# Second attention of a four-layer ViT tower: scores by row group, the softmax on ScalarE, V between the rotations

**Trace summary.** The page is one execution under the profiler, slowest core; times in us unless marked ns, Lnnn a source line. Parts: engine busy times, 40 slices in busy tenths (PEclk is TensorE's granted clock), DMA queues, the critical chain, the costliest instruction groups (busy, mean ns, idle before and its releaser), DMA issues.

```text
span 931.0 us, 14966 instructions
## 1 busy us (share of the span) xinstructions
PE 773.6 (83%) x5997; PEld 673.1 (72%) x5997; DVE 495.1 (53%) x950; ACT 371.6 (40%) x724; POOL 341.9 (37%) x299
## 2 busy tenths in 40 slices
PE   4875586977889999999957789877999999998547
PEld 3543265654689999999945478657999999996434
DVE  0254458976463333343366464447465665644774
ACT  0121229723235655555410455533444444422220
POOL 0520010896154444444115554445343344401440
PEclk9885788998979999999979999978999999998757
DMA  9400040000004242221050000000423113000000
GB/s 374 161 0 1 1 180 1 0 1 1 0 1 181 75 193 92 91 92 46 1 203 0 1 2 1 1 1 1 168 72 134 68 69 108 30 1 1 3 3 24
DMA packets 11701, 55.43 MB, mean 60 GB/s; under 512 B 2451, under 2 KB 3429, under 8 KB 7537
## 3 DMA queue, kind: packets, MB, share of 16 engines
q1 hardware_dynamic: 11632, 54.49, 15.6%
HBM read 53.90 MB, written 0.58 MB: 59 GB/s over the span
## 4 chain that ended last, share of the span: by engine, by line
PE 62%; DVE 18%; POOL 8%; ACT 5%; issue 3%; DMA 2%; SPq 1%; ACTq 0%; DVEq 0%; POOLq 0%
PE PS L447 59%; POOL bc L1031 4%; POOL bc L1030 2%; DVE bc L1755 2%; DMA ring<-ws_dram 1%; PE PS L457 1%; DMA bc<-w_tok_dram 1%; DVE xn L1474 1%; POOL bc L1061 1%; DVE st L1428 1%; DVE xn L1444 1%; DVE xT L1478 1%; PE PS L632 1%; POOL rstd L986 1%; DVE bc L1771 1%
## 5 line engine op out<-in xcount | busy, mean ns | idle before, releaser
L447 PE MATMUL PS<-bc_r 128*128 128x272 f32 x1568 | 313.8, 292 | 11.4 <-DVE w_in L1840 6.2
L447 PEld LDWEIGHTS PS<-bc_r 128*128 128x128 f32 x1568 | 255.4, 192 | 14.3 <-POOL ring_r L1078 5.8
L447 PE MATMUL PS<-bc_r,ring_r 128*128 128x272 f32 x784 | 227.4, 292 | 0.0
L447 PE MATMUL PS<-bc 32*32 32x68 f32 (+11 forms) x1686 | 139.1, 322 | 49.8 <-DVE bc L1933 14.6
L447 PEld LDWEIGHTS PS<-bc 17*32 17x32 f32 (+8 forms) x1686 | 95.8, 147 | 84.6 <-DVE bc L1933 16.3
L447 PEld LDWEIGHTS PS<-bc_r,ring_r 128*128 128x128 f32 x784 | 150.5, 192 | 0.0
L1041 POOL TENSOR_TENSOR ring_r<-ring,bc_r 128x512 fp32r<-128x512 f32 x64 | 85.7, 1343 | 109.4 <-ACT bc_r L1256 108.4
L1078 POOL TENSOR_TENSOR ring_r<-ring,bc_r 128x768 fp32r<-128x768 f32 x44 | 83.4, 1899 | 109.6 <-ACT bc_r L1351 108.4
L1717 DVE TENSOR_TENSOR bc_r<-w_in,bc_r 128x544 fp32r<-128x544 f32 x64 | 51.2, 801 | 123.4 <-ACT bc_r L1278 123.2
L447 PE MATMUL PS<-ring_r,bc_r 128*128 128x272 f32 x512 | 100.8, 292 | 0.8 <-issue 0.6
L986 POOL TENSOR_TENSOR rstd<-var,cst 119x3 f32<-119x3 f32 (+1 forms) x18 | 15.0, 850 | 216.2 <-DVE var L1435 216.2
(11 more groups left out here) (258 smaller groups left out, 1042.4 us busy)
## 6 DMA issues: line engine op xcount, KB each, us to landing
ring<-ws_dram SPq DMA_DIRECT2D x11, 1536.0 KB, 6.6
ring<-ws_dram SPq DMA_DIRECT2D x16, 1024.0 KB, 4.8
bc<-w_cat_dram SPq DMA_DIRECT2D x1, 3080.0 KB, 16.8
bc<-weight_row SPq DMA_DIRECT2D x8, 272.0 KB, 5.4
bc<-w_o_dram SPq DMA_DIRECT2D x2, 1024.0 KB, 14.0
ring<-w_all_dram SPq DMA_DIRECT2D x8, 256.0 KB, 5.1
bc<-patches_dram SPq DMA_DIRECT2D x1, 1632.0 KB
w_in<-w_in_dram SPq DMA_DIRECT2D x1, 1024.0 KB, 6.0
```

Of the source, the lines that this page charges most:

```text
L447: return nc.tensor.matmul(dst, lhsT, rhs, start=start, stop=stop)
```

**Old kernel.**

| what | value |
|---|---|
| profiled execution, own time | 932.87 us |
| its span, granted TensorE clock (mean) | 931.0 us, 0.907 |
| TensorE, VectorE, ScalarE, GpSimd busy | 773.6, 495.1, 371.6, 341.9 us |
| first to last score addition on VectorE (20 units) | 529.0 to 600.1 us |
| ScalarE in a unit of 119 rows: mask, exponential, copy of the transposes, copy of the products | 1.09, 0.60, 0.55, 0.36 us |
| VectorE in such a unit: mask and maximum, sum, reciprocal | 0.65, 0.65, 0.64, 0.18 us |
| ScalarE in the first attention: one exponential of 119x119 with bias and sum, then the read of the sum | 0.39, 0.19 us |
| TensorE in the second layer's feed-forward: waits for VectorE's weighting of the sums (6), for the routing weights (1) | 4.3, 2.3 us |

**Computes.**

```python
h = (x - mu) * jax.lax.rsqrt(var + LN_EPS) * ln_scale + ln_bias
c_q = h @ w_down_q.T                      # 256 -> 128
c_kv = h @ w_down_kv.T
q = (c_q @ w_up_q.T).reshape(b, s, H, DH).transpose(0, 2, 1, 3)
k = (c_kv @ w_up_k.T).reshape(b, s, H, DH).transpose(0, 2, 1, 3)
v = (c_kv @ w_up_v.T).reshape(b, s, H, DH).transpose(0, 2, 1, 3)
q = _apply_rope_subspace(q, DR)
k = _apply_rope_subspace(k, DR)
scale = 1.0 / np.sqrt(DH).astype(np.float32)
scores = jnp.einsum('bhqd,bhkd->bhqk', q, k) * scale
attn = jax.nn.softmax(scores, axis=-1)
out = jnp.einsum('bhqk,bhkd->bhqd', attn, v)
out = out.transpose(0, 2, 1, 3).reshape(b, s, H * DH)
out = out @ w_out.T + residual
```

**Patch.** Second attention: the two layer norms take one set of statistics (the second variance is worked out from the first), and the normalized rows that feed the transposes are written first. The rotation goes in 16 half steps over three pairs of banks, and from the fifth on each is followed by one product of V. The mask of q is gone: the scores of four heads are four products on 32 rows each, in four banks, and each waits until VectorE has read the unit before. GpSimd's subtraction is gone: VectorE scales the maximum by -0.125, and ScalarE takes four exponentials per unit, one per head, with that as bias and the sum written with it. ScalarE's copies now stand ahead of the exponentials in an iteration. The product with V has one bank instead of two.

Elsewhere: in the second layer both halves of an expert's sums are weighted before either is added, and the routing weights are transposed two chunks later. In the third layer's feed-forward the memset of 6656 elements for the next attention is cut into four and moved from chunk 6 to chunks 20, 24, 28 and 32, and the spreading of the routing weights is issued one load later.

```diff
-        scaled = xn_flat[:, 0:TOK].rearrange("p (d t) -> p d t", d=KD)
+        scaled = xn_flat[:, 0:2 * TOK].rearrange("p (s d t) -> p s d t", s=2, d=KD)
...
+        ZEROED = (20, 24, 28, 32)
+        ZERO = zero3[0].shape[1] // len(ZEROED)
...
-                    if g == RING2 // LOADED - 1:
+                    if g == RING2 // LOADED:
                         spread_weights(E2, 2, rwb2)
...
-                    if C == 4:
+                    if C == 6:
                         pe.wait_ge(sem("moe_rw"), 1)
                         last = weight_row(E1, range(4), (0, 0, 1, 1))
-                    if C == 5:
+                    if C == 7:
...
-                for u in range(8):
+
+                def values2(n):
+
+                    i, g = n // 2, n % 2
+                    if n >= 2:
+                        pe.wait_ge(sem("a2_v_sb"), n - 1)
+                    mm(PS[:N[i], 6 + g, :], cT[:, 1, T0[i]:T0[i] + N[i]], w_uv[:, 512 * g:512 * g + 512])\
+                        .then_inc(sem("a2_v"), 1)
+
+                for n in range(16):
+                    u, s = n // 2, n % 2
                     j, pp = u // 4, u % 4
-                    b = 4 * (u % 2)
-                    if u >= 2:
-                        pe.wait_ge(sem("a2_r"), u - 1)
+                    if n >= 3:
+                        pe.wait_ge(sem("a2_r"), n - 2)
                     for eo in range(2):
-                        for s in range(2):
-                            last = mm(PS[:, b + 2 * eo + s, 0:HALF], (w_uq, w_uk)[j][:, 2 * pp + eo, :],
-                                      half(cT[:, j, :], s))
+                        last = mm(PS[:, 2 * (n % 3) + eo, 0:HALF], (w_uq, w_uk)[j][:, 2 * pp + eo, :], half(cT[:, j, :], s))
                     last.then_inc(sem("a2_eo"), 1)
-                for i in range(TILES):
-                    for g in range(2):
-                        n = 2 * i + g
-                        if n < 4:
-                            pe.wait_ge(sem("a2_r"), 7)
-                        elif n < 8:
-                            pe.wait_ge(sem("a2_r"), 8)
-                        else:
-                            pe.wait_ge(sem("a2_v_sb"), n - 7)
-                        mm(PS[:N[i], n % 8, :], cT[:, 1, T0[i]:T0[i] + N[i]], w_uv[:, 512 * g:512 * g + 512])\
-                            .then_inc(sem("a2_v"), 1)
+                    if 4 <= n < 4 + 2 * TILES:
+                        values2(n - 4)
                 pe.wait_ge(sem("a2_v_sb"), 2 * TILES)
+                pe.wait_ge(sem("a2_r"), 16)
...
                 def scores2(u):
                     i, g = u // 4, u % 4
                     r = slice(T0[i], T0[i] + N[i])
-                    if u >= 3:
-                        pe.wait_ge(sem("u_sm"), u - 2)
-
-                    pe.wait_ge(sem("a2_qm"), u + 1)
-                    for m in range(4):
-                        for eo in range(2):
-                            last = mm(PS[:N[i], (0, 1, 6)[u % 3], ROWS * m:ROWS * m + N[i]],
-                                      qm2[:, 8 * (u % 2) + 2 * m + eo, 0:N[i]], k2[:, 2 * m + eo, r], eo == 0, eo == 1)
+                    if u >= 1:
+                        pe.wait_ge(sem("u_sm"), u)
+                    for eo in range(2):
+                        for b in range(4):
+                            w = slice(32 * b, 32 * b + 32)
+                            last = mm(PS[:N[i], b, 0:N[i]], q2[w, 2 * g + eo, r], k2[w, 2 * g + eo, r], eo == 0, eo == 1)
                     last.then_inc(sem("u_s"), 1)
...
-                for u in range(UNITS2 + 1):
-                    if u < UNITS2:
-                        n = N[u // 4]
-                        s = four(sm2[:n, u % 3, :], n)
-                        pool.wait_ge(sem("u_mx"), u + 1)
-                        nc.gpsimd.tensor_tensor(s, s, bc(o2b[u % 3][:n, :].unsqueeze(2), [n, 4, n]), ALU.subtract)\
-                            .then_inc(sem("u_e"), 1)
-                    if u >= 1:
-                        k = u - 1
-                        n = N[k // 4]
-                        s = four(p2[:n, k % 4, :], n)
-                        pool.wait_ge(sem("a2_rc"), k + 1)
-                        nc.gpsimd.tensor_tensor(s, s, bc(o2b[3 + k % 2][:n, :].unsqueeze(2), [n, 4, n]), ALU.mult)\
-                            .then_inc(sem("a2_pn"), 1)
+                for u in range(UNITS2):
+                    n = N[u // 4]
+                    s = four(p2[:n, u % 4, :], n)
+                    pool.wait_ge(sem("a2_rc"), u + 1)
+                    nc.gpsimd.tensor_tensor(s, s, bc(o2b[3 + u % 2][:n, :].unsqueeze(2), [n, 4, n]), ALU.mult)\
+                        .then_inc(sem("a2_pn"), 1)
...
-                    if q == 6 and stop >= 7:
-                        nc.gpsimd.memset(zero3[0], 0.0).then_inc(sem("a3_zero"), 1)
                     pool.wait_ge(sem("w_hi"), C1 + q + 1)
                     nc.gpsimd.tensor_tensor(lo2[:, q % RING2, :], raw2[:, q % RING2, :], as_f32(hi2[:, q % RING2, :]),
                                             ALU.subtract).then_inc(sem("w_lo"), 1)
+                    if q in ZEROED and stop >= 7:
+                        z = ZEROED.index(q)
+                        nc.gpsimd.memset(zero3[0][:, ZERO * z:ZERO * (z + 1)], 0.0).then_inc(sem("a3_zero"), 1)
...
-                def mask2(u):
-                    i, g = u // 4, u % 4
-                    if u >= 2:
-                        act.wait_ge(sem("u_s"), u - 1)
-                    A(qm2[:, 8 * (u % 2):8 * (u % 2) + 8, 0:N[i]], q2[:, :, T0[i]:T0[i] + N[i]], ACT.Identity,
-                      scale=const("quad")[:, g:g + 1]).then_inc(sem("a2_qm"), 1)
-
-                act.wait_ge(sem("a2_qk_sb"), 16)
-                mask2(0)
-                mask2(1)
 
                 def exp2(u):
                     i = u // 4
                     act.wait_ge(sem("u_e"), u + 1)
                     if u >= 4:
                         act.wait_ge(sem("u_t"), u - 3)
-                    v = lambda b, z: b[:N[i], u % z, :].rearrange("p (a b) -> p a b", a=4)[:, :, 0:N[i]]
-                    A(v(p2, 4), v(sm2, 3), ACT.Exp, scale=0.125).then_inc(sem("u_p"), 1)
+                    if u >= 2:
+                        act.wait_ge(sem("a2_pn"), u - 1)
+                    for hh in range(4):
+                        w = slice(ROWS * hh, ROWS * hh + N[i])
+                        ins = A(p2[:N[i], u % 4, w], sm2[:N[i], u % 3, w], ACT.Exp, scale=0.125,
+                                bias=o2b[u % 3][:N[i], hh:hh + 1], accum_out=o2b[3 + u % 2][:N[i], hh:hh + 1])
+                    ins.then_inc(sem("u_p"), 1)
...
                 for u in range(units + 4):
+                    if 4 <= u:
+                        ot2_copy(u - 4)
+                    if 3 <= u <= units + 2:
+                        pt2_copy(u - 3)
                     if u < units:
                         exp2(u)
-                    if 3 <= u <= units + 2:
-                        pt2_copy(u - 3)
-                    if 4 <= u:
-                        ot2_copy(u - 4)
-                    if u + 2 < units:
-                        mask2(u + 2)
...
+                        if L == "n2":
+                            ins = V.tensor_scalar(var[:ROWS, 1, a:b], mv[:ROWS, a:b, 1], 1.0 + LN_EPS, LN_EPS * LN_EPS,
+                                                  ALU.mult, ALU.add)
+                        ins.then_inc(sem("norm_var"), 1)
...
-                for i in range(TILES):
-                    if i in (0, EARLY):
-                        dve.wait_ge(sem("norm_rstd"), 2 * NORMS.index(L) + (1 if i == 0 else 2))
-                    V.tensor_scalar(dst[:N[i], i, :], src[:N[i], i, :], mv[:N[i], i, 0:1], rstd[:N[i], i:i + 1],
-                                    ALU.subtract, ALU.mult).then_inc(sem("norm_xn"), 1)
+                for w, to in ((1, yn), (0, dst)) if L == "n2" else ((0, dst),):
+                    for i in range(TILES):
+                        if i in (0, EARLY):
+                            dve.wait_ge(sem("norm_rstd"), 2 * MEASURED.index(L) + (1 if i == 0 else 2))
+                        V.tensor_scalar(to[:N[i], i, :], src[:N[i], i, :], mv[:N[i], i, 0:1], rstd[:N[i], w, i:i + 1],
+                                        ALU.subtract, ALU.mult).then_inc(sem("norm_xn"), 1)
...
+                weigh(0)
+                if stage == 1 and not last:
+                    weigh(1)
+                if e:
+                    gather(0)
+                if stage == 2 or last:
+                    weigh(1)
+                if e:
+                    gather(1)
 
...
-                    norm_stats("n2b", i, xn)
-                norm("n2b", xn, yn)
...
-                for u in range(8):
-                    b = 4 * (u % 2)
+                for n in range(16):
+                    u, s = n // 2, n % 2
                     t = 4 * (u % 2)
-                    dve.wait_ge(sem("a2_eo"), u + 1)
-                    if u >= 2:
+                    dve.wait_ge(sem("a2_eo"), n + 1)
```

(81 more changed lines are left out.)

16 lines of the change are left out of this document (6 added, 10 removed).

**Forecast.** TensorE was taken to set the pace of the second attention's loop. Gains of 20 + 4.4 + 3.5 + 5 + 4 = 37 us led to 893 us, 8 times in 10 between 883 and 906 us.

**Outcome.** Run time went down by 4.2%.

The changed kernel takes 891.78 us (median of four runs, 889.44 to 892.21) against 930.42 us of the kernel before beside it (930.02 to 931.6): a ratio of 0.9578, 95% interval 0.9559 to 0.9596. The profiled span falls from 931.0 to 890.2 us.

| stretch | before | after | difference |
|---|---|---|---|
| second layer's feed-forward, first to last ReLU | 266.1 to 463.9 | 267.1 to 455.0 | -9.9 |
| from there to the last addition of the second attention | 463.9 to 613.9 | 455.0 to 579.5 | -25.5 |
| from there to the first SiLU of the third layer's feed-forward | 613.9 to 628.2 | 579.5 to 593.8 | 0.0 |
| third layer's feed-forward, first to last SiLU | 628.2 to 831.4 | 593.8 to 790.3 | -6.7 |

A forecast was written before the change was run, and what follows sets the result against it.

The forecast's parts named there:

- sum of 37 us: Whole kernel: 20 for the loop and its start, 4.4 norms, 3.5 V, 5 memset, 4 second layer.
- the 20 that the forecast had for the loop and its start: Second attention: 12.7 us per four units instead of 16.7, about 20 us less over the loop and its start.
- The mask: Second attention's loop: ScalarE loses a mask of 1.09 us, stays near 2.4 us per unit, no longer delays the start.
- The step that failed: Second attention's loop: TensorE falls from about 4.2 to 3.0 us per unit on average, the tile's projection included.
- 0.5 to 0.9 us forecast: Second attention's loop: a unit's scores on 32 rows with 119 columns, against 1.94 us each before.
- The way to end slower: Second attention's loop: less busy TensorE gets the lower clock, 55 us of work doubles, kernel about 936 us; slower: chance 0.03.
- V between the rotations: Ahead of the second attention's loop: V (8.9 us) leaves the chain, rotations become TensorE's work, 3.5 us gained.
- Four exponentials with their sums: Second attention's loop, ScalarE: 1.6 us in place of 0.6, started some 0.4 us apart; near 2.4 us per unit.
- The two norms: Ahead of the second attention's loop: one round of statistics goes, about 4.4 us.
- The second layer's feed-forward: Second layer: the two waits of 4.3 and 2.3 us shrink by about 4 us.
- The memset: Third layer's feed-forward: memset of 5.65 us holds VectorE, TensorE waits 5.62; in four pieces the pipeline hides it: 5 us.

**Why the prediction was right, and where its terms were off.**

The prediction, 893 us in 883 to 906, held 891.8. Its sum of 37 us is met by 38.6, but not because every term was right: the loop and V were sized too large, the second layer and the memset too small. That they make up for each other within 2 us is luck.

From the first scores of the second attention to its end, in the traces (us; idle is the length without TensorE's busy time):

| kernel | length | TensorE busy | idle | mean granted clock |
|---|---|---|---|---|
| before | 86.9 | 73.5 | 13.4 | 0.98 |
| changed, but scores over all 128 rows of the unmasked q | 77.1 | 72.5 | 4.6 | 0.98 |
| changed, but scores over all 128 rows of the masked copy | 86.5 | 79.0 | 7.5 | 0.91 |
| changed | 69.6 | 62.6 | 7.0 | 0.81 |
| changed, with idle products ahead of the loop and in it | 66.2 | 61.5 | 4.7 | 0.97 |

- **The main cause** is that TensorE, which sets the pace of the loop, waits less there and has cheaper score products: this stretch falls by 17.3 us, against the 20 that the forecast had for the loop and its start. 7.5 us are the row groups: with unmasked 128-row scores in their place (a kernel that adds up four heads) it was 77.1 us, and the whole 898.5 instead of 891.8. The other 9.8 us are what that kernel still has of the change, and 8.8 of them are waits: no mask, no subtraction on GpSimd, ScalarE's copies ahead of its exponentials, other banks.
- **The mask** is the part of these 9.8 us that is shown to matter, but not how much. The forecast counted it as a matter of ScalarE's load and of the start. In the kernel before TensorE waited 6.2 us for the masked copy, 4.4 of them in this stretch. Put back with its 128-row scores (and the second layer's order, whose own stage grew by 8.4 us), it made the kernel take 918.6 us instead of 898.5, so 11.7 us came with it, 9.4 of them in this stretch. But only 3.0 of the 9.4 are idle time; the others are TensorE busy for longer, at a mean clock of 0.91 instead of 0.98, which the kernel before, with the same mask, did not have. That this kernel takes almost as long as the one before, 86.5 us against 86.9, is thus no proof that the mask and the 128-row scores were all: it idles 5.9 us less, and its clock takes that back.
- **ScalarE's copies**, which the forecast did not price, are the likely rest. In the kernel before TensorE waited 8.1 us for the copy of the transposes, which stood behind the exponential. With the mask back, but the copies still ahead of the exponentials, it waited 1.5 us for it, so the mask was not the reason for these waits. No run puts the order of the copies back, so its part stays open.
- **The step that failed** is "TensorE falls from about 4.2 to 3.0 us on average". The 4.2 us per unit contained waits: busy it was for 3.7, and in the changed kernel for 3.1. The products did run side by side as read from the other attention: 16 records take 0.69 us at full clock, within the 0.5 to 0.9 us forecast. A record of 32 rows costs 43 ns against 121 ns of one on 128 rows, at the same clock, 2.8 times less. "TensorE: Matmul & The Clock Gate" in the Trainium skill, Part 3, measures 3.07 times for four row tiles of 512 columns; the trace agrees for 119 columns, a little lower. What the sum left out is the clock: from 510 to about 537 us the granted clock was 0.50, and there a unit takes 3.18 us, more than the 2.83 us of the kernel with 128-row scores, whose clock was back at 1.00 behind its first unit.
- **The way to end slower** named just this fall of the clock, for the whole loop, and priced it at 936 us. It came for the first nine units only, and ended in the step with the first projection, which has long products. One idle product in each of the first eight units, and six ahead of the loop, kept the clock at 1.00 and took 4.4 us off, 2.9 of them in the loop. In the changed kernel the clock fell behind TensorE's idle 4.83 us ahead of the loop. Filling only this stretch did not keep it: it then fell in the fifth unit, so the light units are cause enough by themselves. "TensorE: Matmul & The Clock Gate" in the Trainium skill, Part 1, has the clock fall when TensorE idles for long. The fall behind the 4.83 us agrees; the later one came with no wait above 1.14 us, and there the measurement decides.
- **V between the rotations** was sized at 3.5 us. The stretch from the first down-projection to the first scores did shrink, by 4.2 us, and with V put back behind the rotations it is 2.2 us longer again; with the mask put back it is 1.0 us longer. Yet the kernel with V behind took 892.07 us, no more than the changed one. What the forecast left out is the idle stretch that the interleaving opens and the half clock behind it, which take back 1.4 us of the 2.2 from the first scores on; the rest is within the spread.
- **Four exponentials with their sums** were expected to cost ScalarE 1.6 us instead of 0.6 and be harmless. Shown, where no mask stands beside them: with the softmax of before the kernel took 891.67 us.
- **The two norms** were sized at 4.4 us and the stretch shrank by 4.5.
- **The second layer's feed-forward** was the term that was furthest off: 4 us forecast, 9.9 gained between the traces. The forecast took part of the two waits of 4.3 and 2.3 us; they went whole. The second half of TensorE's sum banks is free behind two products on VectorE, where it was behind three operations, and the routing weights are transposed two chunks later. Putting both back cost 8.4 us, 1.8 more than the two waits; no row names that part. The 1.5 us left of the 9.9 were not of the order; the likely reason is the granted clock, 0.87 in the stage's first 14 us in the kernel before and 0.99 in the kernel with the order put back.
- **The memset** was sized at 5 us, and its stage gained 6.7. TensorE's waits for VectorE's splits fell there from 6.2 to 1.5 us. While the memset ran, a VectorE operation on 20 elements took 4.35 us in the kernel before:

```profile
635.99 0.18 DVE L1456 TENSOR_TENSOR misc<-misc 119x20 f32<-119x20 f32 x1
636.20 4.35 DVE L1458 TENSOR_SCALAR misc<-misc 119x20 f32<-119x20 f32 x1
640.59 1.73 DVE L1459 TENSOR_TENSOR misc<-misc 119x20 f32<-119x20 f32 x1
```

The memset ran on GpSimd while VectorE worked out the routing weights. VectorE's operation at 635.99 us ran freely beside the memset (634.87 to 640.52 us), the next was held until its end, and the third until near the end of the GpSimd subtraction after it. "SBUF — State Buffer" in the Trainium skill, section "Who interferes with whom", says that a VectorE operation with two SBUF inputs contends with a GpSimd one that reads SBUF and not with one that only writes it, while a tensor_scalar can take the port pair that the two engines share; the trace agrees in all three. After the stall the granted clock was 0.66 from 640 to 650 us, in the changed kernel 1.00 from 600 us on, so the stall also cost clock; that this makes up what the term lacked is argued, not shown by a run. The memset was put back in none.

**What to carry to other kernels.**

Look for the operand that a slow pipeline step must write before the main engine can start, and for where it stands in its engine's order: here TensorE waited 6.2 us for such a copy. When a part is put back to find its price, compare the busy time, the idle time and the clock of the main engine, and not the whole time alone: with the copy back only 3.0 of 9.4 us were waits, and the rest came with a lower clock. Before an engine is made lighter, ask what its clock will do: half the clock ate much of what the cheaper products gain, and idle work gave 2.9 us of the loop back. A long memset belongs where the engine that it holds up has slack, and in pieces: one of 5.65 us held VectorE for 4.35, and four of 1.49 us held nobody.

**What the runs showed of the hardware.**

The granted clock fell to 0.50 right behind a wait of TensorE of 4.83 us, with row groups and with 128-row scores behind it. With the wait filled it fell all the same in the kernel with row groups, with TensorE's waits all under 1.2 us, after four light units (scores of 0.69 us in each 1.5 to 1.9), and stayed at 0.50 for about 17 us in which it was busy 4.8 to 5.0 us of every 5 with products on 32 rows, small transposes and products with V. It rose in the step that holds the 128-row projection. Unmasked score products on 128 rows at the same place brought it back behind the first unit; with the mask ahead of them it took three. What exactly the chip counts stays open.

While GpSimd's memset of 5.65 us ran, VectorE's tensor_tensor on 20 elements took 0.18 us and its tensor_scalar on as many 4.35 us, until the memset ended.
